# Where the linear term of a group is made, and how the last expert layer is laid out over the array

**Trace summary.** How to read it: one execution, slowest core, us unless ns; L and a number is a source line. 1 busy time by engine, 2 the same in 40 slices (tenths; PEclk the granted TensorE clock), 3 DMA queues, 4 the chain that set the end, 5 groups by cost and what they waited for, 6 DMA issues and landing times.

```text
span 622.4 us, 21777 instructions
## 1 busy us (share of the span) xinstructions
PE 610.9 (98%) x9757; PEld 371.7 (60%) x9757; DVE 552.6 (89%) x1069; ACT 540.3 (87%) x809; POOL 19.9 (3%) x26
## 2 busy tenths in 40 slices
PE   7999999999999999999999999999999999999997
PEld 7655656655556656665556656665556656664553
DVE  6989999999998799989998899799997789699653
ACT  3999969898988988989988998998988898997672
POOL 2010001000100000000100000001000000001000
PEclk9999999999999999999999999999999999999999
DMA  6000000000000000000000000000000000000001
GB/s 231 3 3 2 2 3 2 2 2 3 2 3 2 2 2 4 2 2 3 2 3 2 2 3 2 2 2 3 2 2 2 2 3 3 2 2 3 1 3 35
DMA packets 3645, 5.52 MB, mean 9 GB/s; under 512 B 2400, under 2 KB 2912, under 8 KB 3424
## 3 DMA queue, kind: packets, MB, share of 16 engines
q1 hardware_dynamic: 2832, 2.72, 1.3%
q10 hardware_dynamic: 720, 1.41, 0.7%
HBM read 3.60 MB, written 0.52 MB: 7 GB/s over the span
## 4 chain that ended last, share of the span: by engine, by line
PE 81%; DVE 11%; ACT 6%; issue 1%; ACTq 0%; POOL 0%; DVEq 0%; POOLq 0%
PE ps L1221 59%; DVE D L377 8%; PE ps L1261 5%; ACT D L376 4%; PE ps L1191 2%; PE ps L1249 2%; PE ps L1199 2%; PE ps L1241 1%; PE ps L1367 1%; PE ps L1211 1%; PE ps L1317 1%; PE ps L1204 1%; PE ps L1331 1%; PE ps L1381 1%; PE ps L1152 1%
## 5 line engine op out<-in xcount | busy, mean ns | idle before, releaser
L1221 PE MATMUL ps<-D,hot 128*32 128x256 f32 x8064 | 448.6, 380 | 2.3 <-ACT D L376 1.3
L1221 PEld LDWEIGHTS ps<-D,hot 128*32 128x32 f32 x8064 | 257.7, 110 | 183.3 <-issue 18.5
L376 ACT ACTIVATE D<-qn,neg_x 128x1024 f32<-128x1024 f32 x211 | 223.3, 1142 | 3.2 <-PE ps L1221 2.9
L376 ACT ACTIVATE D<-xc,neg_x 128x1024 f32<-128x1024 f32 x206 | 218.5, 1143 | 3.6 <-PE ps L1221 3.5
L377 DVE TENSOR_SCALAR D<-xc,neg_x 128x1024 f32<-128x1024 f32 x306 | 206.8, 747 | 0.8
L377 DVE TENSOR_SCALAR D<-qn,neg_x 128x1024 f32<-128x1024 f32 x301 | 203.2, 747 | 1.6 <-PE ps L1221 1.2
L437 ACT ACTIVATE A<-ps,neg_xw 128x128 f32<-128x128 f32 x128 | 44.9, 363 | 4.9 <-PE ps L1241 3.6
L443 ACT ACTIVATE AT<-ps 128x512 f32<-128x512 f32 x32 | 19.1, 598 | 18.7 <-PE ps L1249 18.6
L826 DVE TENSOR_TENSOR V<-ps,row 128x512 f32<-128x512 f32 x32 | 20.0, 682 | 7.0 <-PE ps L1199 7.0
L437 ACT ACTIVATION_READ_ACCUMULATOR A<-ps,neg_xw 128x1 f32 x128 | 26.0, 203 | 0.0
L1261 PE MATMUL ps<-AT,V 128*64 128x128 f32 x256 | 25.7, 279 | 0.0
(11 more groups left out here) (182 smaller groups left out, 320.0 us busy)
## 6 DMA issues: line engine op xcount, KB each, us to landing
const<-cols SPq DMA_DIRECT2D x1, 1099.0 KB, 11.4
const<-cols ACTq DMA_DIRECT2D x1, 640.0 KB, 9.1
xc<-x_t SPq DMA_DIRECT2D x1, 520.0 KB, 7.9
row<-rows ACTq DMA_DIRECT2D x1, 512.0 KB, 11.5
out<-D SPq DMA_DIRECT2D x4, 128.0 KB, 2.0
xc<-x_t SPq DMA_DIRECT2D x2, 130.0 KB, 2.3
xc<-x_t SPq DMA_DIRECT2D x1, 260.0 KB, 5.0
row<-rows ACTq DMA_DIRECT2D x1, 149.0 KB, 5.6
```

The costliest lines, as they stand in the source:

```text
L376: return nc.scalar.activation(dst, qn[S % 2][:, :, b, :], ACT.Relu, bias=minus_x)
L1221: ins = nc.tensor.matmul(R(S)[32 * g:32 * g + 32, hd, :], hot[:, hd, at:at + 32], D[:, n % SLOTS, g, hd * GC:(hd + 1) * GC], start=False, ...
```

**Starting point.**

| what | value |
|---|---|
| time, median of 3 runs | 624.5 us (624.24 to 627.46) |
| time of the profiled execution | 624.22 us |
| span of the profiled execution | 622.4 us |
| TensorE matmul busy | 610.9 us (98%) |
| VectorE busy | 552.6 us (89%) |
| ScalarE busy | 540.3 us (87%) |
| `distances`, L1221, 8064 records | 448.6 us busy |
| granted TensorE clock | 1.00 in all stretches |

**Task.**

```python
v = (x @ wqv_w.T + wqv_b).reshape(b, t, 3 * h, d)
q, vf, vb = (v[:, :, :h], v[:, :, h:2 * h], v[:, :, 2 * h:])
k = x[:, :, None, :] * wk[None, None]
a = _l1_scores(q, k)          # -sum_w |q - k| / sqrt(64), 8 heads
a = softmax over the queries, with one zero row added
bf = jnp.einsum('bsdh,bshw->bdhw', a, vf)
bb = jnp.einsum('bdsh,bshw->bdhw', a, vb)
```

```python
h1 = relu(einsum('bsd,edh->bseh', features, expert_w1) + expert_b1)
h2 = relu(einsum('bseh,ehf->bsef', h1, expert_w2) + expert_b2)
expert_out = einsum('bsef,efo->bseo', h2, expert_w3) + expert_b3
combined = sum over the two chosen experts of weight * expert_out
```

**Change tried.** Two things are changed. The linear term of a group (of groups 1 to 7) is made inside the stage of that group: `linear_rows` after set 7 ahead of the `mix` matmuls, `linear_part` after set 11, where it adds to what the sets have summed; before, the two stood after set 11 of the stage ahead (14 in the first stage, 12 in the seventh) and between the two stages. The first set opens the banks instead. In the experts, the first layer now leaves the two experts of a pair crossed over for the second sequence, the second layer puts both experts of a pair on the 128 rows, and the third layer sums over these 128 rows with two matmuls in place of four. The bias term is three matmuls of bfloat16 (the bias is split into three parts by GpSimd ahead of time) in place of one of float32 with a wait behind it; the float32 copy of the transposed routing weights goes away, and `transpose_y` is two transposes in place of four matmuls. The relu of the first layer becomes two operations, that of the second layer one.

```diff
         def y_psum_of(c):
 
-            at = c % 2 * BG * T
-            return ps[:, 6:8, at:at + BG * T]
+            return ps[:, 6 + c % 2, 0:BG * T]
...
+            pool.wait_ge(act_ready, 1)
+            pool.wait_ge(ht_psum, 1)
+            left, whole = cv[0:CK, :], cv_act[0:CK, :]
+            for k in range(PARTS):
+                nc.gpsimd.tensor_copy(b3_b[0:CK, k, :], left if k else cst("b3")[0:CK, :]).then_inc(
+                    b3_split if k + 1 < PARTS else b3_ready, 1)
+                if k + 1 < PARTS:
+                    pool.wait_ge(b3_split, 3 * k + 1)
+                    nc.gpsimd.tensor_copy(whole, b3_b[0:CK, k, :]).then_inc(b3_split, 1)
+                    pool.wait_ge(b3_split, 3 * k + 2)
+                    nc.gpsimd.tensor_tensor(left, left if k else cst("b3")[0:CK, :], whole, ALU.subtract).then_inc(b3_split, 1)
+                    pool.wait_ge(b3_split, 3 * k + 3)
             late_root(0)
             late_root(1)
...
             def first_relu(u):
                 m = UNITS[u][1]
                 act.wait_ge(h1_psum, u + 1)
-                nc.scalar.activation(H1[:, u, :, :], ps[:, 0:2, 0:BG * T], ACT.Relu,
-                                     bias=cst("b1")[:, m:m + 1]).then_inc(h1_ready, 1)
+                for i in range(BG):
+                    k = BG * m + i
+                    nc.scalar.activation(H1[:, u, i, :], ps[:, i, 0:BG * T], ACT.Relu,
+                                         bias=cst("b1")[:, k:k + 1]).then_inc(h1_ready, 1)
 
             def second_relu(u):
+                m = UNITS[u][1]
                 act.wait_ge(h2_psum, u + 1)
-                for j in range(2):
-                    e = 2 * UNITS[u][1] + j
-                    nc.scalar.activation(H2[:, u, j, :], ps[:, 2 + j, 0:BG * T], ACT.Relu,
-                                         bias=cst("b2")[:, e:e + 1]).then_inc(h2_ready, 1)
+                nc.scalar.activation(H2[:, u, :, :], ps[:, 2:4, 0:BG * T], ACT.Relu,
+                                     bias=cst("b2")[:, m:m + 1]).then_inc(h2_ready, 1)
 
             def save_y(c):
                 act.wait_ge(y_psum, NE // 2 * (c + 1))
                 if c > 1:
                     act.wait_ge(back_psum, c - 1)
-                for j in range(2 if c + 1 < len(CHUNKS) else 1):
-                    nc.scalar.activation(yT[:, c % 2, j, :], y_psum_of(c)[:, j, :], ACT.Copy).then_inc(y_saved, 1)
+                nc.scalar.activation(yT[:, c % 2, :], y_psum_of(c), ACT.Copy).then_inc(y_saved, 1)
 ...
                     if S == 0:
-                        if k == 15:
-                            save_rows(1, 4)
...
-                        if S + 1 < NG and k == (14 if S == 6 else 13):
-                            save_rows(S + 1, side(S, 3))
+                        if k == 8:
+                            save_rows(S, side(S, 1))
...
             def first_relu(u):
                 m = UNITS[u][1]
                 dve.wait_ge(h1_psum, u + 1)
-                nc.vector.tensor_scalar(H1[:, u, :, :], ps[:, 0:2, 0:BG * T], cst("b1")[:, m:m + 1], 0.0, ALU.add,
-                                        ALU.max).then_inc(h1_ready, 1)
+                for i in range(BG):
+                    k = BG * m + i
+                    nc.vector.tensor_scalar(H1[:, u, i, :], ps[:, i, 0:BG * T], cst("b1")[:, k:k + 1], 0.0, ALU.add,
+                                            ALU.max).then_inc(h1_ready, 1)
 
             def weigh(u):
-                dve.wait_ge(h2_ready, 2 * u + 2)
+                dve.wait_ge(h2_ready, u + 1)
...
-                                         start=(odd == 0), stop=False, skip_group_check=True, tile_position=(32 * r, 0))
+                                         start=(G == 0 and odd == 0), stop=False, skip_group_check=True, tile_position=(32 * r, 0))
...
             def distances(S, k):
...
                         ins = nc.tensor.matmul(R(S)[32 * g:32 * g + 32, hd, :], hot[:, hd, at:at + 32],
-                                               D[:, n % SLOTS, g, hd * GC:(hd + 1) * GC], start=False,
+                                               D[:, n % SLOTS, g, hd * GC:(hd + 1) * GC],
+                                               start=(S > 0 and k == 0 and hd % 2 == 0),
                                                stop=(k == SETS - 1), skip_group_check=True, tile_position=(0, 32 * g))
...
                     for i in range(BG):
                         rows = slice(C * i, C * i + C)
-                        ins = nc.tensor.matmul(ps[C * j:C * j + C, i, 0:BG * T],
+                        to = C * (i ^ j)
+                        ins = nc.tensor.matmul(ps[to:to + C, i, 0:BG * T],
                                                cst("w1")[rows, (2 * m + j) * C:(2 * m + j + 1) * C],
                                                X2T[rows, CHUNKS[c][0]:CHUNKS[c][1], :], start=True, stop=True,
-                                               skip_group_check=True, tile_position=(C * i, C * j))
+                                               skip_group_check=True, tile_position=(C * i, to))
                 ins.then_inc(h1_psum, 1)
 
...
             def second_layer(u):
 
                 m = UNITS[u][1]
-                pe.wait_ge(h1_ready, u + 1)
+                pe.wait_ge(h1_ready, 2 * u + 2)
                 if u:
-                    pe.wait_ge(h2_ready, 2 * u)
-                for j, i in ((0, 0), (1, 1), (0, 1), (1, 0)):
-                    rows = slice(C * j, C * j + C)
-                    ins = nc.tensor.matmul(ps[C * i:C * i + C, 2 + j, 0:BG * T], cst("w2")[rows, m * C:(m + 1) * C],
-                                           H1[rows, u, i, :], start=True, stop=True, skip_group_check=True,
-                                           tile_position=(C * j, C * i))
+                    pe.wait_ge(h2_ready, u)
+                for i in range(BG):
+                    for j in range(2):
+                        at = C * (i ^ j)
+                        rows = slice(at, at + C)
+                        e = 2 * m + j
+                        ins = nc.tensor.matmul(ps[C * j:C * j + C, 2 + i, 0:BG * T], cst("w2")[rows, e * C:(e + 1) * C],
+                                               H1[rows, u, i, :], start=True, stop=True, skip_group_check=True,
+                                               tile_position=(at, C * j))
                 ins.then_inc(h2_psum, 1)
 
             def spread_weights(u):
                 c, m = UNITS[u]
                 if u in P_BANK:
-                    pe.wait_ge(h1_ready, len(UNITS))
+                    pe.wait_ge(h1_ready, 2 * len(UNITS))
                 elif u:
                     pe.wait_ge(h2c_ready, u)
+                weights = cwT_b[0:CK, CHUNKS[c][0]:CHUNKS[c][1], :]
                 if m == 0:
-                    pe.wait_ge(cwt_ready[CHUNK_PART[c]], 2)
-                for j in range(2):
-                    e = 2 * m + j
-                    ins = nc.tensor.matmul(spread_psum(u)[:, j * BG * T:(j + 1) * BG * T], pick_b[0:CK, e * P:(e + 1) * P],
-                                           cwT_b[0:CK, CHUNKS[c][0]:CHUNKS[c][1], :], start=(j == 0), stop=True,
-                                           skip_group_check=True)
+                    pe.wait_ge(cwt_ready[CHUNK_PART[c]], 1)
+                for i in range(BG):
+                    k = BG * m + i
+                    ins = nc.tensor.matmul(spread_psum(u)[:, i * BG * T:(i + 1) * BG * T], pick_b[0:CK, k * P:(k + 1) * P],
+                                           weights, start=(i == 0), stop=True, skip_group_check=True)
                 ins.then_inc(p_psum, 1)
+                if m == 0:
+                    if c > 1:
+                        pe.wait_ge(y_saved, c - 1)
+                    for k in range(PARTS):
+                        nc.tensor.matmul(y_psum_of(c), b3_b[0:CK, k, :], weights, start=(k == 0), stop=False,
+                                         skip_group_check=True)
 
             def third_layer(u):
 
                 c, m = UNITS[u]
-                y = y_psum_of(c)
-                if m == 0:
-                    if c:
-                        pe.wait_ge(y_saved, 2 * c)
-                    nc.tensor.matmul(y[:, 0, :], cst("b3")[0:CK, :], cwT[0:CK, CHUNKS[c][0]:CHUNKS[c][1], :], start=True,
-                                     stop=False, skip_group_check=True).then_inc(bias_psum, 1)
-                    pe.wait_ge(bias_psum, c + 1)
                 pe.wait_ge(h2c_ready, u + 1)
-                for j in range(2):
-                    for i in range(BG):
-                        rows = slice(C * i, C * i + C)
-                        to = C * (i ^ j)
-                        e = 2 * m + j
-                        ins = nc.tensor.matmul(y[to:to + C, j, :], cst("w3")[rows, e * C:(e + 1) * C], H2c[rows, u, j, :],
-                                               start=(m == 0 and j == 1), stop=(m == NE // 2 - 1), skip_group_check=True,
-                                               tile_position=(C * i, to))
```

(81 more changed lines are left out.)

**After the run.** The kernel needs nearly the same time, 0.29% less.

The changed kernel takes 622.72 us (median of 20 runs, 622.19 to 625.46) against 624.63 us: a ratio of 0.9971, 95% interval 0.996 to 0.9982. That is 1.9 us less where 5.3 us were forecast. The profiled execution of the changed kernel took 625.46 us with a span of 623.6 us, longer than that of the kernel before. Executions of one kernel differ by up to 3.3 us (622.19 to 625.46 us for the changed one, 624.24 to 627.46 us for the one before), and the two traces differ as much in when the first set of matmuls starts: 21.79 us before, 25.03 us after. Spans are therefore compared from the first set on: 622.4 - 21.79 = 600.61 us before, 623.6 - 25.03 = 598.57 us after, 2.0 us less, as the medians say.

The account below looks back on a forecast made before the run. TensorE was taken to bound the stages of groups 1 to 6 and the experts, VectorE the last stage from about 542 us. Gains of 1.3 + 2.0 + 2.1 = 5.4 us gave 619.1 us; 619.3 us was expected, range 616.3 to 622.6 us.

Parts of the forecast that it names:

- so what it no longer does there comes off the time: Stages of groups 1 to 6: TensorE bounds them, so matmul work removed there shortens the kernel by its time.
- The chain of waits: Stages of groups 1 to 6: it stays on TensorE from set to set, taken as showing that TensorE bounds them.
- The linear term of the last group: Last stage: its term moves from a TensorE-bound to a VectorE-bound stretch; of 1.71 us, about 1.3 us gained.
- The switches of array shape: Stages: two switches fewer for each of some six groups, an estimated 0.16 us each, about 2.0 us gained.
- The experts: Four chunks gain 4.0 us in all from bias and way back, 1.9 us given back in third layer: 2.1 us.
- The bias: Experts, each chunk: loses float32 bias (0.64 us, and 0.23 us on the layer behind), gains about 0.35 us of bfloat16 bias.
- The way back to tokens: Experts, each of four chunks: half of it goes, from 1.09 to about 0.6 us.
- The third layer: Experts: streams no less, now differs in shape from the second layer; 12 switches of 0.16 us, 1.9 us given back.
- The way to the other side: TensorE waits for ScalarE before set 8, VectorE's split relus pace the experts: 5.4 us gain becomes 1.5 us loss, 626.0 us.

**Why the prediction was wrong, point by point.**

The forecast was 619.3 us, 5.3 us less; measured are 622.72 us, 1.9 us less.

**The step that failed: "so what it no longer does there comes off the time".** The forecast took TensorE alone as the limit of the stages of groups 1 to 6, since the chain of waits stayed on it from set to set, and summed 3.3 us of gain for the linear term. With the linear term moved and the relu pieces split anew, and the experts left as they were, the kernel took 627.61 us against 625.93 us, a ratio of 1.0021 (1.0004 to 1.0038), and 1.7 us more when counted from the first set on. The main cause of the measured outcome is that VectorE was just covered, not idle: from set 13 of a stage to set 7 of the next it works without a gap, for 38.8 us in one such stretch of the kernel before (359.72 to 398.52 us) and for 38.8 us again in the changed one. The 1.08 us of the linear term on TensorE between the stages gave it the time that it needs. The change puts these matmuls after set 11, where TensorE leads, so their time is paid in full there and is waited for again at the start of the next stage. The second, third, fifth and sixth stage run 1.97, 0.66, 1.19 and 1.22 us over the 0.33 us that each should have gained, 5.0 us in all. With the eight matmuls moved to after set 14 of their own stage, and nothing else, the changed kernel became 2.7 us shorter, 598.57 to 595.85 us from the first set on. With one VectorE piece of each set left out in the first seven stages of both kernels, the changed one is ahead by 8.6 us in place of 2.0 us.

**The chain of waits was read as a margin.** It names the engine that came last, not by how much. The kernel before had VectorE 89% busy over the span, and busy for 66.7 of the 71 us from 20 to 91 us and 66.0 of the 68 us from 92 to 160 us. The trace of before had the warning in it: in the sixth stage TensorE waited 0.58 us for VectorE ahead of set 7, in a stage that the forecast gave to TensorE alone.

**The linear term of the last group.** The forecast had it leave a stretch that TensorE bounds for one that VectorE bounds, with 1.3 us of gain. The last stage grew by 1.49 us up to its last two sets, the full price of the term, and only 0.3 us of that were taken up by a wait that went away behind it (the first 32 matmuls of the last two sets took 3.98 us in the trace before and 3.66 us after). So VectorE's lead in the last stage, read from the chain, had a margin of 0.3 us and not of 1.7 us. The counterpart was overlooked: the term of group 1 left the first stage (that of group 0), whose end VectorE leads too. That stage is 1.95 us shorter and the next one waits 1.97 us more, so that nothing comes of it.

**The switches of array shape.** The forecast put an estimated 0.16 us on each, with two fewer in each of six stages. That was right: the fourth stage is 0.33 us shorter, and so are the fourth and the sixth with VectorE made lighter. The Trainium skill, TensorEngine Tiling (Array Packing), "Key Properties", says that a change of the tiling mode drains TensorE. The traces fit this, with a layer of four quarters at 0.59 us behind another shape and 0.43 us behind its own; what the 0.16 us are spent on they do not show.

**The experts: right way, too small.** 2.1 us were forecast, 3.55 us measured from the first set on with the experts changed alone (621.17 us in all, against 625.93 us). The bias gained 0.54 us a chunk, about as said (0.64 us and 0.23 us behind it, to 0.33 us). Two terms were mis-sized. The way back to tokens, put at 0.6 us as half of 1.09 us, took 0.37 us: a float32 transpose is one record and a float32 matmul two, which the profile of before shows too (four transposes are four records, four matmuls are eight). That is 0.9 us over four chunks. The third layer was to lose 1.9 us in 12 units and lost 1.2 us: in most of the eleven units that the chain shows it takes 0.58 in place of 0.43 us, but the two units that run back to back lose 0.15 us together, and two others nothing to speak of (0.56 to 0.58 us, 0.64 to 0.61 us). The terms as measured, 4 x 0.72 us of way back and 4 x 0.54 us of bias less 1.2 us in the third layer, make 3.8 of the 4.15 us by which the end of the kernel is shorter; the other 0.3 us were not traced to rows. Against it stands GpSimd's splitting of the bias, not counted at all, which slows VectorE in the fifth stage and costs 0.54 us of the kernel's time.

**The new split of the relu pieces**, passed over in the forecast, is worth 1.2 us: with the old one the changed kernel took 599.76 us from its first set in place of 598.57 us. The 1.7 us that the move of the linear term costs have this gain in them already.

**The way to the other side** was to be ScalarE late before set 8, at 0.7 us in each of seven stages; the rest of its 6.9 us, in the experts, had no number. It didn't come: in the fourth stage set 7 and what follows it took 6.49 us against 6.05 us before, which is the 0.43 us of the moved matmul and no wait. It was VectorE that held, and earlier in the stage.

**What to carry to other kernels.**

When TensorE is 98% busy and a second engine nearly as busy, ask of each stretch which engine has no gaps in it, not which one ends the chain; filler on the first engine costs nothing where the second has none, and full price elsewhere. Work that can be moved freely between stages belongs inside the stretch that the other engine leads: the same eight matmuls cost 2.7 us less three sets later. A change of two halves should be timed by halves, as here one half cost 1.7 us and the other brought 3.55 us.

**What the runs showed of the hardware beyond what was expected.**

Seven casts and subtractions of 36x128 elements on GpSimd, over 4.8 us, slowed VectorE's operations beside them: five pieces took 3.67 us in place of 3.40 us and a tiny `den` operation 0.38 us in place of 0.17 us. It stands in the traces of all five kernels that have the casts (`den` at 0.26 us with VectorE made lighter, 0.37 to 0.38 us in the others) and in none of the three without (0.16 to 0.17 us).

The executions of one program differ by up to 3.3 us, as the start does between the traces. In the trace before, ten records of the convolution's matmuls took 1.19 us at about 9 us into the run; in the trace after, 2.13 us at about 11 us, and the usual 1.19 us again later (at 42 us), while the granted clock reads 1.00 in both. So TensorE was 1.8 times as slow there, and for some 7 us longer (to about 13.6 us in place of 6.9 us), behind the same 16 matmul records at 1.92 us. In two other traces eight records at about 8 us are slow (1.92 in place of 1.05 us) and the ten behind them take 1.19 and 1.45 us; there the first set starts in between, at 23.44 and 23.81 us. That this was the lower of the clock's two levels, 1.2 in place of 2.4 GHz, is near at hand but not shown, as the granted clock does not say so. The Trainium skill, TensorE: Matmul & The Clock Gate, "What's actually happening", says that how many matmuls at the start run at the lower clock differs from run to run of one kernel. The traces here are one execution of each kernel and cannot show that; the times of one kernel, 622.19 to 625.46 us, fit it. For differences of 2 us the time is better taken from the first set on.
